# The small operand of VectorE's two broadcast products, moved from SBUF to PSUM in a graph network kernel

### Which function is being tuned?

```python
def gat(x, edge_index, W, a_src, a_dst):          # round 0 of the kernel
    src, dst = edge_index
    h = einsum('ni,hio->hno', x, W)               # 8 heads of 32
    e = leaky_relu((h @ a_src)[:, src] + (h @ a_dst)[:, dst], 0.2)
    e = exp(e - max(e))
    s = segment_sum(e.T, dst)
    out = segment_sum((e / (s[dst].T + 1e-10))[..., None] * h[:, src], dst)
    return out.reshape(N, 256) + x

def gcn(x, W, b, src, dst, w):                    # rounds 1 and 2
    h = x @ W
    return segment_sum(w[:, None] * h[src], dst) + b

x = layernorm(x + gat(x, ...))
h = gcn(x, W1, b1, ...)
y = leaky(gcn(leaky(concat(h, x[root])), W2, b2, ...))
x = layernorm(x + leaky(concat(y, h[root]) @ Wl + bl))
```

### What was edited?

In round 0 ScalarE computes the Exp twice: once into PSUM (`prob_p`), which VectorE's product now reads, and once into `work` as before, which TensorE still sums. In rounds 1 and 2 ScalarE copies the 12 weight columns of the next block into PSUM (`w_p`), and VectorE's product reads them there. To make room, two small PSUM places move, and the features of round 1 use bank 0 for both slots.

```diff
+        top_row = banks[5][0:1, 384:384 + P]
+        max_col = banks[5][:, 384:385]
+        w_p = banks[1][:, 0:BLOCK]
+        prob_p = [banks[4 + s][:, 288:288 + BLOCK * H] for s in (0, 1)]
...
                     act.wait_ge(neg_ready, blk.b + 1)
+                    act.activation(prob_p[s][0:rows, 0:n * H], leaky[0:rows, 0:n * H], ACT.Exp,
+                                   bias=neg_max[s][0:rows, 0:1]).then_inc(prob_ready, 1)
                     act.activation(gathered(s, TW)[0:rows, 0:n, D:D + H], leaky[0:rows, 0:n * H].rearrange("p (c h) -> p c h", h=H), ACT.Exp,
                                    bias=neg_max[s][0:rows, 0:1]).then_inc(prob_ready, 1)
...
-                    act.activation(h_t[bt.slot][:, k, 0:n], banks[bt.slot][:, k * P:k * P + n], ACT.Identity,
+                    act.activation(h_t[bt.slot][:, k, 0:n], banks[0][:, k * P:k * P + n], ACT.Identity,
...
+            def copy_w(r, blk):
+
+                n = sum(blk.sizes)
+                at_least(act, R[r]["hot_ready"], blk.b)
+                act.sem_inc(waited, 1)
+                act.activation(w_p[:, 0:n], w_now[:, bass.ds(blk.chunk, n)], ACT.Copy).then_inc(w_ready, 1)
+
             def act_round(r, i, features, *finish):
 
                 def step(blk, nxt, bt):
+                    if nxt:
+                        copy_w(r, nxt)
                     later_idx(r, blk, nxt)
...
                 if blk:
                     pe.wait_ge(R[0]["hot_ready"], blk.b + 1)
+                    pe.wait_ge(prob_ready, blk.b * 3 + 2)
                 sum_scaled(0)
...
-                at_least(pe, p2_act, 2 * (bt.b - 1))
+                at_least(pe, p2_act, 2 * bt.b)
...
                 if q == 0:
-
+                    dve.wait_ge(prob_ready, blk.b * 3 + 3)
...
-                    dve.wait_ge(prob_ready, blk.b * 2 + 2)
+                    dve.wait_ge(prob_ready, blk.b * 3 + 1)
                     for q, size in enumerate(blk.sizes):
...
-                        pr = gathered(s, TW)[0:rows, c0:c0 + size, D:D + H]
+                        pr = prob_p[s][0:rows, c0 * H:(c0 + size) * H].rearrange("p (c h) -> p c h", h=H)
                         dve.tensor_tensor(v, v, pr.unsqueeze(3).broadcast_to((rows, size, H, HD)), ALU.mult).then_inc(scaled, 1)
...
                 dve.wait_ge(hot_step, (r - 1) * NBLOCKS + blk.b + 1)
+                dve.wait_ge(w_ready, (r - 1) * NBLOCKS + blk.b + 1)
                 h3 = hot[s][0:rows, 0:n * WINDOW].rearrange("p (c j) -> p c j", j=WINDOW)
-                dve.tensor_tensor(h3, h3, w_now[0:rows, bass.ds(blk.chunk, n)].unsqueeze(2).broadcast_to((rows, n, WINDOW)),
+                dve.tensor_tensor(h3, h3, w_p[0:rows, 0:n].unsqueeze(2).broadcast_to((rows, n, WINDOW)),
                                   ALU.mult).then_inc(R[r]["hot_ready"], 1)
```

More of the change, by code:

```diff
@@ L377, in build @@
         cleared = sem("cleared")
+        w_ready = sem("w_ready")
         p2_h, p2_act, p2_z, p2_row = sem("p2_h"), sem("p2_act"), sem("p2_z"), sem("p2_row")
@@ L637, in softmax @@
                     act.sem_inc(waited, 1)
-                    act.activation(neg_max[s][:, :], banks[5][:, 448:449], ACT.Copy).then_inc(neg_ready, 1)
+                    act.activation(neg_max[s][:, :], max_col, ACT.Copy).then_inc(neg_ready, 1)
                     act.wait_ge(neg_ready, blk.b + 1)
+                    act.activation(prob_p[s][0:rows, 0:n * H], leaky[0:rows, 0:n * H], ACT.Exp,
+                                   bias=neg_max[s][0:rows, 0:1]).then_inc(prob_ready, 1)
                     act.activation(gathered(s, TW)[0:rows, 0:n, D:D + H], leaky[0:rows, 0:n * H].rearrange("p (c h) -> p c h", h=H), ACT.Exp,
@@ L678, in attend_plain @@
                 neg = neg_max[TAIL[-1].slot]
-                act.activation(neg[:, :], banks[5][:, 448:449], ACT.Copy).then_inc(neg_ready, 1)
+                act.activation(neg[:, :], max_col, ACT.Copy).then_inc(neg_ready, 1)
                 act.wait_ge(neg_ready, 1)
@@ L788, in windows @@
                     first_idx(r)
+                    copy_w(r, full_block(0, 0))
                     over_blocks_batches(act, step, features, finish_batch)
@@ L901, in attend @@
                     pe.wait_ge(top_done, blk.b + 1)
-                    pe.transpose(banks[5][0:1, 320:320 + rows], top[0:rows, 0:1], ident[0:rows, 0:rows]).then_inc(top_turned, 1)
+                    pe.transpose(top_row[:, 0:rows], top[0:rows, 0:1], ident[0:rows, 0:rows]).then_inc(top_turned, 1)
                 if last and len(last.sizes) > 1:
@@ L908, in attend @@
                     pe.sem_inc(waited, 1)
-                    pe.matmul(banks[5][:, 448:449], minus_ones[0:1, :], run_max[s][0:1, 0:1], start=True, stop=True).then_inc(max_wide, 1)
+                    pe.matmul(max_col, minus_ones[0:1, :], run_max[s][0:1, 0:1], start=True, stop=True).then_inc(max_wide, 1)
                 if last:
@@ L955, in attend_plain @@
                 pe.wait_ge(top_done, 1)
-                pe.transpose(banks[5][0:1, 320:320 + P], top[:, 0:1], ident[:, :]).then_inc(top_turned, 1)
+                pe.transpose(top_row, top[:, 0:1], ident[:, :]).then_inc(top_turned, 1)
                 pe.wait_ge(max_run, 1)
-                pe.matmul(banks[5][:, 448:449], minus_ones[0:1, :], run_max[0][0:1, 0:1], start=True, stop=True).then_inc(max_wide, 1)
+                pe.matmul(max_col, minus_ones[0:1, :], run_max[0][0:1, 0:1], start=True, stop=True).then_inc(max_wide, 1)
                 plain_turn(1, 0)()
@@ L986, in mm_h @@
                 pe.sem_inc(waited, 1)
-                at_least(pe, p2_act, 2 * (bt.b - 1))
+                at_least(pe, p2_act, 2 * bt.b)
                 for f in range(KB):
                     for k in range(KB):
-                        mm = pe.matmul(banks[s][:, f * P:f * P + n], W1s[:, k, f * P:(f + 1) * P],
+                        mm = pe.matmul(banks[0][:, f * P:f * P + n], W1s[:, k, f * P:(f + 1) * P],
                                        sums3[:, k, bass.ds(bt.n0, n)], start=(k == 0), stop=(k == KB - 1))
@@ L1209, in attend @@
                     dve.wait_ge(top_turned, blk.b + 1)
-                    dve.tensor_scalar(turned_top[0:1, 0:rows], banks[5][0:1, 320:320 + rows], run_max[1 - s][0:1, 0:1], LOWEST,
+                    dve.tensor_scalar(turned_top[0:1, 0:rows], top_row[:, 0:rows], run_max[1 - s][0:1, 0:1], LOWEST,
                                       ALU.max, ALU.max, accum_out=run_max[s][0:1, 0:1]).then_inc(max_run, 1)
@@ L1297, in attend_plain @@
                 dve.wait_ge(top_turned, 1)
-                dve.tensor_scalar(turned_top[0:1, :], banks[5][0:1, 320:320 + P], run_max[1][0:1, 0:1], LOWEST,
+                dve.tensor_scalar(turned_top[0:1, :], top_row, run_max[1][0:1, 0:1], LOWEST,
                                   ALU.max, ALU.max, accum_out=run_max[0][0:1, 0:1]).then_inc(max_run, 1)
```

### Where does the old version spend its time?

The page is one execution under the profiler, slowest core; times in us unless marked ns, Lnnn a source line. Parts: engine busy times, 40 slices in busy tenths (PEclk is TensorE's granted clock), DMA queues, the critical chain, the costliest instruction groups (busy, mean ns, idle before and its releaser), DMA issues.

```text
span 7009.3 us, 90555 instructions
## 1 busy us (share of the span) xinstructions
PE 4590.5 (65%) x19770; PEld 2664.2 (38%) x19770; DVE 2611.4 (37%) x6123; ACT 1385.3 (20%) x3703; POOL 5053.6 (72%) x5001
## 2 busy tenths in 40 slices
PE   7466666666666665776766767676666666666665
PEld 5243433433433332444444434443333333333333
DVE  4444454444444465222222222223333333333333
ACT  1122222222222252111111111111111111111111
POOL 0777777777777724777777777776777777777776
PEclk9788888888888866778778877877777777777777
DMA  5333333333333334333333333333333333333333
GB/s 167 85 98 100 98 99 100 99 98 99 99 99 97 99 117 132 109 108 109 109 109 108 109 108 108 109 109 93 113 114 115 114 114 115 115 115 114 115 115 96
DMA packets 391353, 758.35 MB, mean 108 GB/s; under 512 B 137655, under 2 KB 231672, under 8 KB 391318
## 3 DMA queue, kind: packets, MB, share of 16 engines
q0 software_dynamic: 239136, 659.92, 33.0%
q10 hardware_dynamic: 70462, 52.75, 2.4%
q1 hardware_dynamic: 81720, 45.29, 2.3%
HBM read 704.52 MB, written 53.05 MB: 108 GB/s over the span
## 4 chain that ended last, share of the span: by engine, by line
PE 33%; POOL 27%; issue 20%; DMA 11%; DVE 6%; DVEq 2%; ACT 1%; ACTq 1%; POOLq 0%; SPq 0%
POOL work L531 27%; PE wide L874 27%; DMA work<-table,idx 10%; PE wide L1002 2%; PE wide L848 1%; DVEq L1153 1%; PE wide L886 1%; DMA table_dst<-work 1%; PE wide L909 1%; DVE sums L1443 1%; DVE hot L1146 1%; DVE hot L1390 1%; DVE turned_top L1210 0%; DVE score L1200 0%; DVE small L1308 0%
## 5 line engine op out<-in xcount | busy, mean ns | idle before, releaser
L531 POOL DMA_INDIRECT work<-table,idx x4983 | 5020.4, 1008 | 1763.7 <-issue 1640.5
L874 PE MATMUL wide<-work,hot 128*64 128x256 f32 (+1 forms) x9966 | 3259.3, 491 | 1261.1 <-DMA work<-table,idx 939.5
L874 PEld LDWEIGHTS wide<-work,hot 128*64 128x64 f32 x9966 | 1677.4, 178 | 2517.1 <-issue 1874.5
L612 ACT ACTIVATE group_sums<-wide 64x256 f32<-64x256 f32 (+1 forms) x1248 | 472.2, 378 | 2640.4 <-PE wide L874 2640.4
L1401 DVE TENSOR_TENSOR sums<-sums,wide 128x128 f32 x832 | 240.2, 289 | 1942.7 <-PE wide L886 1766.5
L886 PE MATMUL wide<-ident,group_sums 64*128 64x64 f32 x2496 | 417.2, 248 | 192.1 <-ACT group_sums L612 175.2
L1223 DVE TENSOR_TENSOR work<-work 128x1024 f32<-128x1024 f32 x416 | 484.2, 1218 | 3.5 <-ACT shrink L642 3.5
L886 PEld LDWEIGHTS wide<-ident,group_sums 64*128 64x128 f32 x2496 | 251.9, 140 | 527.5 <-issue 504.5
L1146 DVE TENSOR_TENSOR hot<-rel_cols,iota_f 128x768 f32<-128x768 f32 (+1 forms) x420 | 399.5, 951 | 103.3 <-DVE sums L1401 94.1
L1408 DVE SCALAR_TENSOR_TENSOR heads<-heads 128x182 f32<-128x182 f32 (+1 forms) x276 | 97.9, 355 | 729.1 <-ACT heads L751 435.4
L589 ACT ACTIVATE idx<-idx_cols 128x12 int32 (+1 forms) x420 | 86.6, 207 | 1420.1 <-DMA work<-table,idx 1397.3
(11 more groups left out here) (126 smaller groups left out, 2877.2 us busy)
## 6 DMA issues: line engine op xcount, KB each, us to landing
work<-table,idx POOLq DMA_INDIRECT x4983
table<-work ACTq DMA_DIRECT2D x48, 264.0 KB, 2.3
heads<-table SPq DMA_DIRECT2D x137, 91.0 KB
table<-heads ACTq DMA_DIRECT2D x137, 91.0 KB
out<-heads ACTq DMA_DIRECT2D x137, 91.0 KB
work<-in_x SPq DMA_DIRECT2D x48, 256.0 KB, 2.6
work<-in_x SPq DMA_DIRECT2D x24, 512.0 KB, 3.4
table<-work ACTq DMA_DIRECT2D x24, 512.0 KB, 3.9
```

The lines of the kernel that those rows point to most:

```text
L531: pool.indirect_dma_start(gathered(blk.slot, widths[r])[0:blk.rows, c, :], None, tables[r], bass.IndirectOffsetOnAxis(ap=idx[blk.slot][0:b ...
L612: act.activation(group_sums[half][:, 0:widths[r]], banks[2 + half][0:WINDOW, 0:widths[r]], ACT.Copy).then_inc(R[r]["group_copied"], 1)
L874: mm = pe.matmul(banks[2 + half][0:WINDOW, 0:widths[r]], hot[blk.slot][0:rows, c * WINDOW:(c + 1) * WINDOW], gathered(blk.slot, widths[r]) ...
```

### How fast was the old version?

| what | value |
|---|---|
| profiled execution, span | 7009.3 us |
| median of the timed runs | 7010.85 us |
| POOL (GpSimd) busy | 5053.6 us, 72% |
| PE busy | 4590.5 us, 65% |
| DVE (VectorE) busy | 2611.4 us, 37% |
| ACT (ScalarE) busy | 1385.3 us, 20% |
| L531 gathers (POOL) | 4983 x 1008 ns = 5020.4 us |
| L1223 products, round 0 (DVE) | 416 x 1218 ns = 484.2 us |
| L1390 products, rounds 1 and 2 (DVE) | 280 x 949 ns = 265.8 us |
| L1146 one-hot (DVE) | 420 x 951 ns = 399.5 us |
| L589 copy of 128x12 (ACT) | 420 x 207 ns = 86.6 us |
| chain that ended last | PE 33%, POOL 27%, issue 20%, DMA 11%, DVE 6% |

### What was expected?

The prediction took GpSimd's serial stream of indirect gathers as the bound. From 7011 us it subtracted 175 us for round 0 and 25 us for rounds 1 and 2, giving 6811 us, range 6765 to 6865 us.

### Faster or slower?

Change in run time: -2.9%.

The kernel takes 6811.52 us (median of 4 runs, 6806.95 to 6813.97) against 7011.77 us of the kernel before (now the median of 4 runs), a ratio of 0.9714 with an interval of [0.9702, 0.9726]. The profiled execution spans 6811.0 us instead of 7009.3 us.

The account below looks back on a forecast made before the run.

Parts of the forecast that it names:

- What bounds the kernel: GpSimd issues 4983 indirect gathers one after the other; a block of 12 needs at least 15.0 us; other engines fit inside.
- The mechanism: A gather starting during a VectorE product of two SBUF operands waits until it nearly ends; a small PSUM operand avoids this.
- The products' own length: VectorE's products with their small operand in PSUM were to keep an unchanged length.
- the added ScalarE work: Off the path: L1223 already waits for L1146, and the weight copy has the 0.96 us of L1146 to finish in.
- The term for round 0: Gather excess 1.4 us a block, about 195 us for 139 blocks, mostly on L1223; 175 us of it taken back.
- The term for rounds 1 and 2: Gather excess about 0.3 us a block, hits seen on L1146 with both operands kept in SBUF; 25 us for both rounds.

### Why the total was right, and two of its terms were not

**What bounds the kernel: right.** The prediction took GpSimd's stream of gathers as the bound. The changed kernel's gathers were busy for 201 us less (5020.4 to 4819.3 us) and the span shrank by 198 us (7009.3 to 6811.0 us). The 0.30 us between two gathers stayed (0.309 us in the mean of round 0, before and after), and no other engine took over: in round 0 after the change the stretch of 1661 gathers takes 2095 us, 1.26 us a gather, against 1.25 us of an undisturbed one.

**The mechanism: right, and it is the main cause.** The prediction said that a gather that starts during a VectorE product of two SBUF operands waits until that product has nearly ended, and that a small operand in PSUM lets gathers pass. Before, the gathers that started during the scaling products of round 0 took 203 us more than 0.95 us each; after, none was delayed. With the same change, but the probabilities written to a separate SBUF tile instead of PSUM, and all order and waits kept, the kernel took 7013.7 us, against 7007.0 us of the kernel before in the same series, and the delay was back with 201 us. So the memory that the operand lies in is the cause of the gain, not the added Exp, the order or the earlier wait. The Trainium skill's page "SBUF — State Buffer", section "Who interferes with whom", states that a VectorE instruction with two SBUF inputs contends with a GpSimd instruction that reads SBUF, and that one with at most one SBUF input, outside the two-port performance modes, does not. The trace agrees for these gathers, which read their indices from SBUF: a gather that started in the middle of the scaling products took 0.94 us with the operand in PSUM, where one took 1.97 us before.

**The products' own length and the added ScalarE work: right.** The products took 1212 and 944 ns after, 1218 and 949 ns before. ScalarE's 88 us more (1385.3 to 1473.2 us) were off the path but for some 7 us at most: the kernel with all of this work, but the probabilities in SBUF, took that much more than the kernel before.

**The term for round 0: too small.** It was put at 175 us; it measured 199 us. The prediction took the excess of the round as 195 us from a part of it, where all its gathers give 202 us (1779.71 - 1661 x 0.95), and it kept back 20 us as not on the scaling products, where 3 us stayed. The other candidate, the one-hot product, held gathers up by only 2.3 us before and 6.3 us after: before the change it began 0.08 to 0.44 us after a gather's start in eight blocks of ten and lasted 0.96 us, so that the next start, 1.25 us after the first, met its end or missed it.

**The term for rounds 1 and 2: wrong.** It was put at 25 us without a row that shows it, though the prediction itself saw the delays on the one-hot product just ahead; it measured 2 us (0.2 and 1.8 us of gather time). The operand that moved belongs to the second of two products that run back to back, together about 2 us, while gathers start every 1.25 us. About one gather per block is caught, and if one of the two products lets it pass, the other catches it or the next: with the weights in PSUM the one-hot product delayed gathers by 39 and 44 us in the two rounds, and with the one-hot product's operand there instead, the weight product did by 41 and 33 us. With the weights alone put back in SBUF the changed kernel took 6810.7 us, with the one-hot product's operand in PSUM instead of the weights 6809.3 us, and with both 6721.8 us. Each move alone gave nothing clear of noise, and both together 89 us. That the total came out within a microsecond of the forecast is thus luck: two misses of about 24 us cancelled.

**What stays open.** Why the caught gathers keep nearly the same total when one of the two products is freed is not shown. The gathers of rounds 1 and 2 were busy for 1616 to 1622 us each in all five kernels that leave at least one of the two products with SBUF operands alone, and for 1573 and 1575 us in the one that frees both. One would expect this if the products came at a fixed point between two gather starts, but they do not: in round 2 the one-hot product began 0.54 us after the latest gather start in the median before the change, 0.82 us after it, and 0.26 us with only the one-hot product's operand in PSUM.

### What carries over to other kernels?

Where a stream of indirect gathers from GpSimd sets the time, look for gathers that take longer than the rest and see which VectorE instruction ran when they started; those with two SBUF operands are the ones to change, and a small broadcast operand moved to PSUM by ScalarE cost some 7 us at most here, for a gain of 200 us. Change every such product that stands in a row: freeing one of two was worth at most 3 us, freeing both 89 us. The Trainium skill's page "PSUM — Partial Sum Buffer", section "PSUM bank collisions raise a hardware error", states that no two engines may access the same PSUM bank in the same partition at the same time. No run here shows such a collision; the change keeps to this by moving the features to one bank, so that the weights have another to themselves in rounds 1 and 2.

### What did the runs show of the hardware?

- **The hold is at the start of the gather, and it ends 0.13 us before the product does.** A gather that started in a VectorE product of two SBUF operands ended 0.95 us after a point 0.13 us ahead of the product's end, before the change (median 0.130 us over 212 gathers delayed by the scaling product and 0.130 us over 197 delayed by a one-hot product). A gather that has started was not held by a product that began after it: before the change a product of two SBUF operands began during 318 running gathers, and none of these took over 0.98 us. One that started at 1506.04 us, 0.04 us ahead of a one-hot product, took 0.95 us.
- **The hold goes one way.** The Trainium skill's page "SBUF — State Buffer", section "SBUF: two separate sides", states that whichever of a VectorE instruction with two SBUF inputs and a GpSimd instruction that reads SBUF starts first gets the shared port pair for its whole instruction, while the other fully blocks. Before the change, a scaling product that began in the first 0.1 us of a running gather lasted at most 1.26 us (44 of them), against 1.22 us in the median, while the gather went on for more than 0.8 us. Here the measurement differs from the Trainium skill's page, and it decides: a gather that ran held the product up by some 0.04 us at most.
- **VectorE operations with one operand in PSUM delayed no gather**, in the three shapes counted: before the change 102 gathers started during the 91x256 sums (L1418) and 211 during the 128x128 sums of rounds 1 and 2 (L1401), and their mean excess was below zero; after it 342 started during the 128x1024 scaling products, and none took over 0.96 us.
